# A sandwich block of linear attention and ternary feed-forward on 8 cores: prologue, first slots and epilogue in a new order

## The chip, the cores and the metric

The kernel runs on the 8 cores of one Trainium2 chip. Each core gets two of the sixteen sequences (1024 tokens of 256 values) and all weights, and works alone; nothing is exchanged. The metric is the device time of the slowest core in microseconds, the median of the runs.

## What is computed

The reference, cut to what matters (layernorm without weights is written `norm`; H is 16 heads of 16 values):

```python
def attn(x):                       # x: (16, 1024, 256)
    q = elu(x @ Wq.T) + 1; k = elu(x @ Wk.T) + 1; v = x @ Wv.T      # split into 16 heads
    kv_cumsum = cumsum(einsum('blhd,blhe->blhde', k, v), axis=1)
    out = einsum('blhd,blhde->blhe', q, kv_cumsum)
    denom = clip(einsum('blhd,blhd->blh', q, cumsum(k, axis=1)), 1e-06, None)
    return (out / denom[..., None]).reshape(B, L, 256) @ Wo.T

def ffn(x):                        # ternary(W) = sign(W) where |W| > 0.5 * mean|W|, else 0
    h = gelu(x @ ternary(W_fc).T)                                   # 256 -> 1024
    h = layernorm(h) * ln_w + ln_b
    return h @ ternary(W_proj).T                                    # 1024 -> 256

x = x + norm(attn(norm(x)))
x = x + norm(ffn(norm(x)))
```

## The kernel before

Bass, five instruction streams written by hand (`@block.sync`, `gpsimd`, `scalar`, `vector`, `tensor`), tied by semaphores. A tile is 128 tokens; a core has 16 tiles (TILES), 8 per sequence (TPB), in blocks of 4 (TB). `one_batch` runs once per sequence and yields one slot per tile. In slot t an engine works on three tiles at once: attention of tile t (scores in two halves, causal mask on VectorE for head pairs 2 and 3 and on GpSimd for 0 and 1, numerator from `probs` and `v_pad`, division by `den_rows` into `oT`, output product with `w_oT`, norm, residual: x1), `hidden_half` (256 to 1024) and GELU of tile t-1, and turning, splitting and `project_out` (1024 to 256) of tile t-2. One part of the next block's front (turn xn, project keys and queries, project values, turn keys) stands in each slot too. Products that need precision take their input as a sum of two fp32r parts (`_hi`, `_lo`): ScalarE copies the high part, VectorE subtracts it to get the low one. Row norms use `bn_stats`/`bn_aggr` on VectorE and a power of -0.5 on GpSimd. PSUM has eight banks: `bank_s[0..3]`, `bank_x[0..1]`, `bank_g0`, `bank_g1`.

Ahead of the slots stands the prologue: x of the first block and all weights are loaded (L239 to L250, one queue, in the order written), `first_norms`/`first_normalised` (L734, L746), the transposes `turn_xn` (L1010), `w_kqv_hi` by ScalarE (L504) and `w_kqv_lo` by GpSimd in three parts (L325), then `project_kq` for the two query parts (m = 2, 3) and the two key parts (0, 1), and `project_v`. The weights of the feed-forward part are made ternary on the way: `abs_sums` on ScalarE sums |W|, `total_abs` on TensorE adds over partitions, `cuts` gives the threshold, `below_cut` and `above_cut` on VectorE each pass over half a matrix. `centre_fc` multiplies the ternary W_fc by I - 1/D on TensorE, which takes the mean out ahead of the hidden product; `fc_out` copies it back. `sum_bias` and `spread_bias` put ln_b through W_proj. `keep_clock(n, bank)` (L1074) issues n matmuls of zeros whose result nobody reads. Behind the last slot stands the epilogue, written out for tiles 14 (n) and 15 (m), on each engine.

Order is the order of the code; `reached(engine, semaphore, count)` is a wait. A wait holds everything behind it on its engine.

## Time and profile before

| | us |
|---|---|
| median of the runs (269.85 to 279.32) | 270.09 |
| the profiled execution's own time | 267.58 |
| its span on the slowest core (core 6) | 265.8 |
| span of the fastest core (core 1) | 262.4 |
| TensorE busy, matmuls | 240.5 (90%) |
| VectorE busy | 193.8 (73%) |
| ScalarE busy | 152.2 (57%) |
| GpSimd busy | 128.0 (48%) |
| HBM read | 5.77 MB |

PE is TensorE's matmuls, PEld its weight loads, DVE VectorE, ACT ScalarE, POOL GpSimd, SP the queue that issues loads. Busy time is summed over the whole span; what an engine is worth at one place is read from the timeline there. The chain of work that ended last goes back from the last instruction, at each step to what released it. PEclk is the granted TensorE clock as a share of 2.4 GHz.

### The profile page before, as it was taken

How to read it: one execution, taken by the hardware profiler on the slowest of the kernel's cores; microseconds unless marked ns; L12 is line 12 of the kernel's file. 1: busy time of each engine (PE TensorE's matmuls, PEld its weight loads, DVE VectorE, ACT ScalarE, POOL GpSimd, SP SyncE). 2: the span in 40 equal slices, each digit the busy share in tenths (PEclk: the TensorE clock that was granted, in tenths of full speed). 3: DMA queues.
4: the chain of work that ended last, by engine and by line, in shares of the span. 5: the costliest groups of instructions: out<-in, count | busy, mean ns of one | idle time of the engine just before them, and what ended most of it. 6: DMA issues, size and time to landing. Idle time of an engine off the chain costs nothing.

```text
span 265.8 us, 6610 instructions; the slowest of 8 cores (262.4 to 265.8 us)
## 1 busy us (share of the span) xinstructions
PE 240.5 (90%) x1923; PEld 182.3 (69%) x1923; DVE 193.8 (73%) x458; ACT 152.2 (57%) x338; POOL 128.0 (48%) x243
## 2 busy tenths in 40 slices
PE   7679789999999989999989999999999999998890
PEld 2358456776878777687768686878686858776770
DVE  5246976756978865779898864679887786877673
ACT  0367823457558564696466756975574554644560
POOL 4161302543565554547494624264757283664235
PEclk9959979999999999999999999999999999999998
DMA  5996000000000000000000000000000000000001
GB/s 118 316 263 174 3 0 0 4 0 4 0 21 2 22 1 13 10 2 21 1 22 0 22 1 23 2 21 0 23 0 23 0 23 0 23 0 22 2 20 39
DMA packets 6642, 8.28 MB, mean 31 GB/s; under 512 B 592, under 2 KB 5968, under 8 KB 6608
## 3 DMA queue, kind: packets, MB, share of 16 engines
q1 hardware_dynamic: 6320, 7.61, 10.0%
q8 instruction: 16, 0.26, 0.4%
q10 hardware_dynamic: 288, 0.26, 0.3%
q14 instruction: 18, 0.15, 0.2%
HBM read 5.77 MB, written 2.10 MB: 30 GB/s over the span
## 4 chain that ended last, share of the span: by engine, by line
PE 56%; DVE 16%; issue 12%; ACT 5%; POOL 3%; DMA 3%; DVEq 3%; POOLq 0%; SPq 0%; ACTq 0%
PE ps L1026 9%; PE ps L1164 9%; PE ps L1205 7%; PE ps L1125 6%; PE ps L1318 5%; PE ps L1339 4%; DVE hid_u L801 3%; DMA k_tok<-w_kqv_t 3%; PE ps L1036 3%; PE ps L1154 3%; PE ps L1064 3%; ACT uT L381 2%; PE ps L1307 2%; DVEq L664 2%; PE ps L1351 2%
## 5 line engine op out<-in xcount | busy, mean ns | idle before, releaser
L338 POOL TENSOR_SCALAR_AFFINE_SELECT probs<-raw 128x256 f32<-128x256 f32 x64 | 31.4, 518 | 32.3 <-ACT raw L381 32.2
L472 ACT ACTIVATE hid_u<-ps,x_rstd 128x512 f32<-128x512 f32 x30 | 20.6, 688 | 27.9 <-PE ps L1125 27.7
L1205 PE MATMUL ps<-q_par,kT 32*128 32x256 f32 x256 | 31.7, 421 | 2.1 <-ACT raw L381 1.7
L1164 PE MATMUL ps<-w_projT,uT 128*128 128x256 f32 x240 | 31.7, 284 | 1.5 <-DVE uT L808 1.5
L1164 PEld LDWEIGHTS ps<-w_projT,uT 128*128 128x128 f32 x240 | 29.2, 188 | 4.5 <-issue 4.3
L312 POOL TENSOR_TENSOR ffn_rstd<-ffn_ve,minus_half 128x1 f32<-128x1 f32 x16 | 14.0, 877 | 37.4 <-DVE ffn_ve L814 37.4
L1205 PEld LDWEIGHTS ps<-q_par,kT 32*128 32x128 f32 x256 | 16.8, 183 | 15.9 <-issue 15.5
L785 DVE TENSOR_TENSOR probs<-ps,causal 128x256 f32<-128x256 f32 x64 | 24.1, 414 | 5.0 <-PE ps L1205 4.8
L801 DVE SCALAR_TENSOR_TENSOR hid_u<-hid_u,hid_neg_mean,ln_w_rows 128x512 f32<-128x512 f32 x30 | 24.9, 865 | 2.6 <-DVE hid_neg_mean L793 1.4
L381 ACT ACTIVATE uT<-ps 128x512 fp32r<-128x512 f32 x30 | 17.5, 601 | 11.5 <-PE ps L1154 11.2
L808 DVE TENSOR_TENSOR uT<-ps,uT 128x512 fp32r<-128x512 f32 x30 | 19.8, 683 | 4.8 <-ACT uT L381 3.7
L295 POOL TENSOR_TENSOR ln_ve<-ln_mv,eps_col 128x1 f32<-128x1 f32 x40 | 14.2, 355 | 18.7 <-DVE ln_mv L666 17.1
L381 ACT ACTIVATE raw<-ps 128x256 f32<-128x256 f32 x64 | 21.1, 382 | 3.3 <-PE ps L1205 3.2
L1154 PE MATMUL ps<-ident,hid_u 128*128 128x128 f32 x120 | 18.3, 278 | 4.9 <-DVE hid_u L801 4.4
L1125 PE MATMUL ps<-w_fcT,x1T_hi 128*128 128x512 f32 x64 | 22.6, 434 | 0.0
L1154 PEld LDWEIGHTS ps<-ident,hid_u 128*128 128x128 f32 x120 | 12.9, 141 | 10.6 <-issue 10.4
L1078 PE MATMUL ps<-idle_rows 128*128 128x512 bf16 x61 | 18.5, 445 | 1.7 <-POOL idle_rows L274 1.7
L1125 PE MATMUL ps<-w_fcT,x1T_lo 128*128 128x512 f32 x64 | 20.0, 394 | 0.0
L1318 PE MATMUL ps<-probs,v_pad 128*32 128x128 f32 x512 | 18.1, 284 | 0.7 <-ACT kq_neg L396 0.7
L1339 PE MATMUL ps<-w_oT,oT 128*128 128x256 f32 x64 | 16.6, 381 | 1.7 <-DVE oT L922 1.7
L497 ACT ACTIVATE hid_sq<-hid_u,hid_neg_mean 128x1024 f32<-128x1024 f32 x15 | 17.5, 1166 | 0.0
L298 POOL TENSOR_TENSOR ln_rstd<-ln_ve,minus_half 128x1 f32<-128x1 f32 x24 | 15.4, 643 | 3.7 <-POOL ln_ve L295 0.4
(157 smaller groups left out, 530.7 us busy)
## 6 DMA issues: line engine op xcount, KB each, us to landing
out<-out_sb SPq DMA_DIRECT2D x16, 128.0 KB, 1.7
x_all<-x SPq DMA_DIRECT2D x3, 512.0 KB, 12.4
hid_u<-w_fc_t SPq DMA_DIRECT2D x1, 1024.0 KB, 11.8
v_pad<-w_proj_t SPq DMA_DIRECT2D x1, 1024.0 KB, 16.7
k_tok<-w_kqv_t SPq DMA_DIRECT2D x1, 768.0 KB, 8.6
ln_w_rows<-ln_w SPq DMA_DIRECT2D x1, 512.0 KB, 12.4
x_all<-x ACTq DMA_DIRECT2D x2, 128.0 KB, 3.3
x_all<-x SPq DMA_DIRECT2D x2, 128.0 KB, 3.0
```

Of the source, the lines that this page charges most:

```text
L338: pl.affine_select(out=probs[:, j, h], in_=raw[:, i, 2 * h:2 * h + 2], compare_op=ALU.is_ge, fill=0.0, base=0, pattern=[[0, 2], [1, P]], c ...
L381: return sc.activation(dst, src, ACT.Copy)
L472: sc.activation(hid_of(n)[:, half * HALF_F:(half + 1) * HALF_F], ffn_bank(n)[half], ACT.Gelu, scale=x1_rstd[:, n % 4:n % 4 + 1], accum_out ...
L785: ve_.tensor_tensor(probs[:, j, h], bank_s[j][:, 2 * h * P:2 * (h + 1) * P].rearrange("p (e t) -> p e t", t=P), causal[:].unsqueeze(1).to_ ...
L801: ve_.scalar_tensor_tensor(u_of(n)[:, cols], hid_of(n)[:, cols], hid_neg_mean[:, n % 2:n % 2 + 1], ln_w_rows[:, cols], ALU.add, ALU.mult). ...
L1026: op = te.matmul(bank, w[:, a, cols], xT[:, a], start=i == 0, stop=i == len(parts) - 1)
L1125: op = te.matmul(ffn_bank(tiles - 1)[n], part[:, a], w_fcT[:, a, n * HALF_F:(n + 1) * HALF_F], start=i == 0, stop=i == 3)
L1154: op = te.transpose(ffn_bank(n)[half][:, c * P:(c + 1) * P], u_of(n)[:, f * P:(f + 1) * P], ident[:])
L1164: op = te.matmul(ffn_bank(n)[0][:, 0:D], uT_of(n, i)[:, c * P:(c + 1) * P], w_projT[:, c], start=i == 0 and c == 0, stop=i == 1 and c == F ...
L1205: op = te.matmul(bank_s[j][:, 2 * h * P:2 * (h + 1) * P], kT[rows, b, h, cols], q_par[rows, h, r].rearrange("p e t -> p (e t)"), start=Tru ...
L1318: op = te.matmul(bank_g0[rows, h * P:(h + 1) * P], v_pad[:, b, r, h * HH + 2 * j + e], probs[:, j, h, e], start=t == 0 and h == 0 and e == ...
L1339: op = te.matmul(bank_g1[:, 0:D], oT[:, a], w_oT[:, a], start=a == 0, stop=a == KH - 1)
```

## The change

It puts work in another order at three places and moves some of it to other engines. What is computed stays the same.

- Loads: the weights of keys, queries and values come as three DMAs, queries first; x of the second block is issued ahead of W_fc, W_o ahead of W_proj.
- ScalarE: a one-value Exp of `eps_col` before the first wait; `w_kqv_hi` in three copies, one ahead of the two `xnT_hi` copies; `abs_sums` of W_fc goes from ahead of the projections' evictions to behind `k_tok_out` in slot 0, that of W_proj to the end of slot 0; `w_o_means` stands between.
- VectorE: first norms in pairs of tiles; `w_kqv_lo` moves here from GpSimd; the mask of the first half of scores goes between the two scans; the ternary steps are spread around the oT of slots 0 and 1; the split of `xnT` goes behind x1.
- TensorE: the first transposes tile by tile; `w_kqv_lo` is waited for only at the third matmul; fillers: 22 become 19, of those in slots 0 and 1 (4, 3, 3, 3, 2) remain 8, 3 and 3, and the four in each of the last four slots go; the two centring products stand apart, one ahead of the first slot-1 output product, one among the key and query projections behind it.
- End: `project_out` of tile 13 is done in a half ahead of the last oT and a half behind the hidden product of tile 14, that of tile 14 in pieces between the transposes of tile 15; `hidden_half` of tile 15 goes ahead of the transposes of tile 14; the last addition goes from GpSimd to VectorE.

```diff
-            sp.dma_start(kqv_nat, w_kqv_t.rearrange("(a p) d -> p a d", p=P)).then_inc(kqv_loaded, 16)
+            for m in (1, 0, 2):
+                part = slice(m * D, (m + 1) * D)
+                sp.dma_start(kqv_nat[:, :, part], w_kqv_t[:, part].rearrange("(a p) d -> p a d", p=P)).then_inc(kqv_loaded[m], 16)
+            sp.dma_start(x_all[:, TB:2 * TB], x_blocks[0, 1]).then_inc(x_loaded[1], 16)
...
+            act.wait_ge(const_step, 1)
+            sc.activation(gelu_probe[:], eps_col[:, 0:1], ACT.Exp)
+
+            def w_hi_out(m):
+
+                act.wait_ge(kqv_loaded[m], 16)
+                part = slice(m * D, (m + 1) * D)
+                copy(w_kqv_hi[:, :, part], kqv_nat[:, :, part]).then_inc(w_hi_ready, 1)
+
+            w_hi_out(1)
             xnT_out(0, bank_g0, 0)
             xnT_out(1, bank_s[3], 0)
+            w_hi_out(0)
+            w_hi_out(2)
...
                         k_tok_out(1, bank_g1, 0, 0)
+                        act.wait_ge(k_ready, 1)
+                        w_o_means()
+                        abs_sums(0, fc_nat, fc_loaded, w_projT[:].rearrange("p c d -> p (c d)"))
                         widen_den(0, 0, False)
...
-            first_norms(0)
-            first_normalised(0)
+            for pair in range(2):
+                first_norms(0, pair)
+            for pair in range(2):
+                first_normalised(0, pair)
+            w_lo_of(1, 1)
             split_xnT(0, bank_g0, 0)
             split_xnT(1, bank_s[3], 0)
-            first_norms(1)
+            w_lo_of(0, 2)
+            w_lo_of(2, 3)
+            for pair in range(2):
+                first_norms(1, pair)
...
-            for h in range(KH):
-                sum_k(h, 0, 0)
+            sum_k(0, 0, 0)
+            mask_half(0, 0)
+            sum_k(1, 0, 0)
             multiply_qk(0, 0)
-            above_cut(0, 0, fc_nat, fc_flat)
-            mask_half(0, 0)
...
+                    if first and t == 0:
+                        above_cut(0, 0, fc_nat, fc_flat)
+                    if first and t == 1:
+                        above_cut(1, 0, proj_nat, proj_flat)
+                    if last and t == TPB - 1:
+                        split_x1T(T0 + t - 1)
...
-            keep_clock(22, bank_x[1])
+            keep_clock(19, bank_x[1])
             pe.wait_ge(consts_ready, 1)
-            turn_xn(0, bank_g0, 0, 0)
-            turn_xn(1, bank_s[3], 0, 0)
+            for r in range(TB):
+                reached(pe, xn_ready, r + 1)
+                for h, bank in enumerate((bank_g0, bank_s[3])):
...
             keep_clock(4, bank_x[1])
-            pe.wait_ge(w_lo_ready, 1)
+            pe.wait_ge(w_hi_ready, 1)
             project_kq(2, bank_s[0], 0)
...
                     if first and t == 0:
-                        denominators(bank_g0, 0)
-                        total_abs(1, bank_x[0])
+                        keep_clock(8, bank_g0)
+                        denominators(bank_x[0], 0)
                         pe.wait_ge(k_tok_ready, 1)
-                        keep_clock(3, bank_x[1])
-                        pe.wait_ge(den_read, 1)
+                        total_abs(0, bank_x[1])
...
                             project_kq(1, bank_s[3], ng)
                             sum_bias()
+                            centre_fc(1)
                             project_kq(2, bank_s[2], ng)
                             spread_bias()
+                            pe.wait_ge(fc_ready, 2 * KH)
...
             turn_x1(m)
+            hidden_half(0, m + 1)
+            hidden_half(1, m + 1)
             turn_u(0, n)
-            hidden_half(0, m + 1)
             turn_u(1, n)
-            hidden_half(1, m + 1)
-            project_out(n)
+            reached(pe, uT_lo_ready, 2 * (TILES - 3) + 2)
+            project_part(n, 0)
             turn_u(0, m)
+            project_part(n, 1, (0,))
             turn_u(1, m)
-            keep_clock(4, bank_g0)
-            project_out(m)
+            project_part(n, 1, (1,))
+            project_part(m, 0)
+            project_part(m, 1)
```

`project_part(n, i, halves)` is `project_out` for the high (i = 0) or low (i = 1) part of `uT` and for the halves named. In the rows below, `k_tok` in a weight copy is the buffer that holds the key, query and value weights at first, and `hid_u` that of W_fc.

ScalarE in the prologue, from its two x loads to the first eviction of a query projection. Before:

```order
L501 DMA x_all<-x 128x256 x2
L381 ACTIVATE w_kqv_hi<-k_tok 128x1536
L381 ACTIVATE xnT_hi<-ps 128x512 x2
L510 ACTIVATE probs,abs_sum<-hid_u 128x2048
L518 ACTIVATE kq_neg<-ps 128x512
```

After:

```order
L511 DMA x_all<-x 128x256 x2
L514 ACTIVATE gelu_probe<-eps_col 128x1
L391 ACTIVATE w_kqv_hi<-k_tok 128x2x256
L391 ACTIVATE xnT_hi<-ps 128x512 x2
L391 ACTIVATE w_kqv_hi<-k_tok 128x2x256 x2
L544 ACTIVATE kq_neg<-ps 128x512
L547 ACTIVATE kq_pos<-ps 128x512
```

One copy of 1536 columns became three of 512, two of them behind `xnT_hi`; a one-value Exp stands ahead, and the sum over W_fc (2048 columns) is gone from here.

VectorE in slot 0, from the writing of kT to the reciprocal of the denominators. Before:

```order
L864 SCALAR_TENSOR_TENSOR kT<-kq_neg,kq_pos 128x1024
L705 SCALAR_TENSOR_TENSOR k_sum<-ones,kT 128x512 x2
L714 TENSOR_TENSOR qk_sum<-qT,k_sum 128x1024
L774 SCALAR_TENSOR_TENSOR w_fcT<-hid_u,cut,hid_sq 128x1024
L785 TENSOR_TENSOR probs<-ps,causal 128x256 x2
L663 BN_STATS ln1_stats<-x_all 128x6
L666 BN_AGGR ln1_mv<-ln1_stats 128x2
L785 TENSOR_TENSOR probs<-ps,causal 128x256 x2
L750 TENSOR_SCALAR xn<-x_all,first_mv,first_rstd 128x256 x4
L719 TENSOR_SCALAR den<-ps 128x64
L726 RECIPROCAL den_inv<-den 128x64
```

After:

```order
L898 SCALAR_TENSOR_TENSOR kT<-kq_neg,kq_pos 128x1024
L726 SCALAR_TENSOR_TENSOR k_sum<-ones,kT 128x512
L806 TENSOR_TENSOR probs<-ps,causal 128x256 x2
L726 SCALAR_TENSOR_TENSOR k_sum<-ones,kT 128x512
L735 TENSOR_TENSOR qk_sum<-qT,k_sum 128x1024
L684 BN_STATS ln1_stats<-x_all 128x6
L687 BN_AGGR ln1_mv<-ln1_stats 128x2
L806 TENSOR_TENSOR probs<-ps,causal 128x256 x2
L740 TENSOR_SCALAR den<-ps 128x64
L747 RECIPROCAL den_inv<-den 128x64
```

The first mask (`probs`) went ahead of the second scan (`k_sum`), half a ternary matrix and the second block's normalisation (`xn`) left the stretch.

TensorE from behind the turn of x1 of tile 15 to the end. Before:

```order
L1154 MATMUL ps<-ident,hid_u 128x128 x4
L1125 MATMUL ps<-w_fcT,x1T_hi 128x512 x2
L1125 MATMUL ps<-w_fcT,x1T_lo 128x512 x2
L1154 MATMUL ps<-ident,hid_u 128x128 x4
L1125 MATMUL ps<-w_fcT,x1T_hi 128x512 x2
L1125 MATMUL ps<-w_fcT,x1T_lo 128x512 x2
L1164 MATMUL ps<-w_projT,uT 128x256 x16
L1154 MATMUL ps<-ident,kq_pos 128x128 x8
L1078 MATMUL ps<-idle_rows 128x512 x4
L1164 MATMUL ps<-w_projT,xnT_hi 128x256 x8
L1164 MATMUL ps<-w_projT,xnT_lo 128x256 x8
```

After:

```order
L1174 MATMUL ps<-w_fcT,x1T_hi 128x512 x2
L1174 MATMUL ps<-w_fcT,x1T_lo 128x512 x2
L1174 MATMUL ps<-w_fcT,x1T_hi 128x512 x2
L1174 MATMUL ps<-w_fcT,x1T_lo 128x512 x2
L1203 MATMUL ps<-ident,hid_u 128x128 x8
L1223 MATMUL ps<-w_projT,uT 128x256 x8
L1203 MATMUL ps<-ident,kq_pos 128x128 x4
L1223 MATMUL ps<-w_projT,uT 128x256 x4
L1203 MATMUL ps<-ident,kq_pos 128x128 x4
L1223 MATMUL ps<-w_projT,uT 128x256 x4
L1223 MATMUL ps<-w_projT,xnT_hi 128x256 x8
L1223 MATMUL ps<-w_projT,xnT_lo 128x256 x8
```

The hidden product of tile 15 (`x1T`) stands together and ahead of the turns of tile 14 (`hid_u`), the output product of tile 14 (`uT`) lies in three pieces between the turns of tile 15 (`kq_pos`), and the fillers (`idle_rows`) are gone.

## Rows read from the trace of the kernel before

**Rows 1.** Table of cores: span, mean granted clock.

```profile
core 1: 262.4 us, clock 0.979
...
core 6: 265.8 us, clock 0.976
```

**Rows 2.** Chain that ended last: start us, us, what. The first 21 us.

```profile
1.97 8.61 DMA k_tok<-w_kqv_t
...
11.94 1.49 ACT w_kqv_hi L381
13.57 1.27 POOL w_kqv_lo L325
15.09 5.46 PE ps L1026 x12
```

**Rows 3.** Timeline of PE: start us, us, engine, line, operation, tiles, [idle before].

```profile
1.73 7.64 PE L1078 MATMUL ps<-idle_rows 128*128 128x512 bf16 x22 [1.73 <-POOL idle_rows L274]
...
10.45 1.03 PE L1078 MATMUL ps<-idle_rows 128*128 128x512 bf16 x4
...
26.46 1.04 PE L1078 MATMUL ps<-idle_rows 128*128 128x512 bf16 x4
...
36.37 1.86 PE L1318 MATMUL ps<-probs,v_pad 128*32 128x128 f32 x32
...
59.89 0.62 PE L1125 MATMUL ps<-w_fcT,x1T_hi 128*128 128x512 f32 x2
```

**Rows 4.** Timeline of DVE on core 1.

```profile
36.00 0.42 DVE L922 TENSOR_TENSOR oT<-ps,den_rows 128x256 f32<-128x256 f32 x1 [1.30 <-ACT den_rows L381]
```

**Rows 5.** Timeline of DVE on core 6.

```profile
25.10 1.23 DVE L864 SCALAR_TENSOR_TENSOR kT<-kq_neg,kq_pos 128x1024 f32<-128x1024 f32 x1 [0.76 <-ACT kq_pos L521]
...
30.08 1.28 DVE L774 SCALAR_TENSOR_TENSOR w_fcT<-hid_u,cut,hid_sq 128x1024 fp32r<-128x1024 f32 x1
31.28 0.75 DVE L785 TENSOR_TENSOR probs<-ps,causal 128x256 f32<-128x256 f32 x2
31.94 0.42 DVE L663 BATCH_NORM_STATS2 ln_stats<-x_all 128x6 f32<-128x256 f32 x1
...
39.17 0.42 DVE L922 TENSOR_TENSOR oT<-ps,den_rows 128x256 f32<-128x256 f32 x1 [0.96 <-ACT den_rows L381]
```

**Rows 6.** Timeline of ACT on core 6.

```profile
13.33 1.07 ACT L381 ACTIVATE xnT_hi<-ps 128x512 fp32r<-128x512 f32 x2
...
27.26 1.91 ACT L510 ACTIVATE kq_pos<-v_pad 128x2048 f32<-128x2048 f32 x1
...
31.91 1.08 ACT L381 ACTIVATE k_tok<-ps 128x512 f32<-128x512 f32 x2
```

**Rows 7.** Stretches: length, busy us of each engine, PEclk, DMA share, GB/s.

```profile
0.00:6.50 6.50, 4.77 (x12) 1.74 (x13) 3.89 (x12) 0.00 (x0) 2.88 (x15) 1.00 0.56 115
0.00:8.20 8.20, 6.47 (x18) 2.40 (x19) 4.08 (x13) 0.00 (x0) 4.11 (x17) 1.00 0.63 155
14.00:15.00 1.00, 0.00 (x0) 0.00 (x0) 0.99 (x2) 1.00 (x2) 1.00 (x2) 0.56 1.24 231
35.00:36.00 1.00, 1.00 (x4) 0.25 (x4) 0.90 (x3) 0.20 (x1) 0.00 (x0) 0.50 0.00 0
```

**Rows 8.** Page, part 6: DMA issues, KB each, us to landing.

```profile
x_all<-x SPq DMA_DIRECT2D x3, 512.0 KB, 12.4
```

**Rows 9.** Timeline of the SP queue.

```profile
13.62 3.89 SPq L250 DMA_DIRECT2D x_all<-x  x2
```

**Rows 10.** Timelines of PE, DVE and POOL near the end.

```profile
248.28 0.38 PE L1133 MATMUL ps<-ident,x 128*128 128x128 f32 x2
...
259.67 0.48 DVE L829 SCALAR_TENSOR_TENSOR y<-ps,ffn_rstd,bias_rows 128x256 f32<-128x256 f32 x1 [0.80 <-POOL ffn_rstd L312]
...
262.19 0.73 DVE L671 TENSOR_SCALAR y_n<-y,end_mv,end_rstd 128x256 f32<-128x256 f32 x1 [0.85 <-POOL end_rstd L298]
...
263.06 0.72 POOL L318 TENSOR_TENSOR out_sb<-y_n,x 128x256 f32<-128x256 f32 x1 [0.29 <-DVE y_n L671]
```

More of the change, by code:

```diff
@@ L731, in split_xnT, with first_norms @@
                 ve_.tensor_tensor(xnT_lo[:, h], bank, xnT_hi[:, h], ALU.subtract).then_inc(xnT_lo_ready, 1)
-            def first_norms(b):
-                for r in range(TB):
+            def first_norms(b, pair):
+                for r in range(2 * pair, 2 * pair + 2):
                     if b == 0:
@@ L861, in _ @@
             op.then_inc(q_par_ready, 1)
+            for pair in range(2):
+                first_normalised(1, pair)
             dve.wait_ge(kq_exp, 2)
@@ L909, in one_batch @@
                         op.then_inc(w_o_ready, 1)
+                        cuts(0, bank_x[1])
+                        below_cut(0, 0, fc_nat)
                     if first and t == 1:
+                        above_cut(0, 1, fc_nat, fc_flat)
                         cuts(1, bank_x[0])
-                        ternary(1, 0, proj_nat, proj_flat)
+                        below_cut(1, 0, proj_nat)
                     if down:
@@ L915, in one_batch @@
                             split_uT(half, T0 + t - 2)
-                    if up:
+                    if up and not (last and t == TPB - 1):
                         split_x1T(T0 + t - 1)
@@ L1110, in spread_bias @@
                 pe.wait_ge(bias_pair_ready, 1)
-                te.matmul(bank_x[0][:, D:2 * D], ones[0:2, 0:P], bias_pair[:], start=True, stop=True).then_inc(bias_spread, 1)
+                te.matmul(bank_s[0][:, D:2 * D], ones[0:2, 0:P], bias_pair[:], start=True, stop=True).then_inc(bias_spread, 1)
             def hidden_half(n, tiles):
@@ L1163, in project_out, with project_part @@
                             reached(pe, ready, 2 * n + 2)
-                        op = te.matmul(ffn_bank(n)[0][:, 0:D], uT_of(n, i)[:, c * P:(c + 1) * P], w_projT[:, c],
+                        op = te.matmul(y_bank(n)[:, 0:D], uT_of(n, i)[:, c * P:(c + 1) * P], w_projT[:, c],
                                        start=i == 0 and c == 0, stop=i == 1 and c == FC - 1)
                 op.then_inc(y_done, 1)
+            def project_part(n, i, halves=(0, 1)):
+                for half in halves:
+                    reached(pe, uT_lo_ready if i else uT_hi_ready, 2 * n + half + 1)
+                    for c in range(half * (FC // 2), (half + 1) * (FC // 2)):
+                        op = te.matmul(y_bank(n)[:, 0:D], uT_of(n, i)[:, c * P:(c + 1) * P], w_projT[:, c],
+                                       start=i == 0 and c == 0, stop=i == 1 and c == FC - 1)
+                if i and halves[-1]:
+                    op.then_inc(y_done, 1)
             def score_half(h, n, g, ng, b, r, after_front):
```

193 lines of the change are left out of this document (102 added, 91 removed).

## The prediction

> **What bounds the kernel now.** I read the table of cores first: the slowest core spans 265.8 us and the fastest 262.4 [rows 1], so the time is that of one core's chain. Then the chain of work that ended last, in order of time. It has no single engine: up to 15 us it is a weight load, a table load, a copy and a subtraction, and only then TensorE [rows 2]. The page's busy table gives TensorE 90% of the span, but that is the steady state. In the first 60 us and the last 20 TensorE waits for others or runs at its lower clock. The steady slots in between keep their order (only a filler goes, below), so the sum is made of two stretches: from the start to the first hidden product of the feed-forward part, which starts at 59.89 us [rows 3], and from the last slot's output product to the end.
>
> Does time saved early reach the end? Core 1 writes its first oT at 36.00 us, core 6 at 39.17 [rows 4, 5]; their spans differ by 3.4 us [rows 1]. So 3.2 us early is worth about 3.4 at the end: one for one.
>
> All times below are on core 6, whose execution took 267.58 us (span 265.8 and 1.8 around it). The median of the runs is 270.09, 2.5 above that one execution; I take the gain off the median.
>
> **A: up to the first projection.** Now: the 768 KB of key, query and value weights are issued at 1.97 and land at 10.58; ScalarE loads its table (up to 11.94), copies all 1536 columns (1.49), GpSimd subtracts the first third (1.27), and TensorE starts at 15.09 [rows 2]. The change cuts the load in three, query part first, loads the table while nothing is there to do, copies a third (512 columns; two such copies of xnT_hi take 1.07 [rows 6]), and gives the subtraction to VectorE, whose result the first two matmuls don't need.
> When does the query part land? In order of issue it ends with 768 KB moved (512 KB of x before it), all three with 1280 KB. The rows show 115 GB/s up to 6.5 us, so 748 KB, and 155 GB/s up to 8.2, so 1271 KB; yet the whole was reported at 10.58, 2.4 us after 8.2 [rows 7, 2]. With the same 2.4 us behind 6.5 the query part lands at 8.9, key and value parts at about 9.8 and 10.6. Bounds: it can't land before x has (about 4 us), and I know no reason for later than 10.6.
> Of the Trainium skill, "DMA: Bandwidth & Descriptors" (Anatomy of one DMA) gives a DMA about 2.0 us plus its bytes at 436 GB/s. By that, an estimate, 768 KB would take 3.8 us where this trace has 8.6 for it, so the trace disagrees; three pieces paid one after another would come at about 6.6, 9.2 and 11.8, and TensorE would start at the same time as in my sum, because of what follows.
> The other input of the first projection is the turned x. Norms in pairs let the first two tiles through early, and 19 fillers of 0.35 us end at 8.3 instead of 9.4 (22 take 7.64 [rows 3]); the eight transposes, about 1.0, then end at 9.4. ScalarE: third of weights 8.97 to 9.6, two xnT_hi copies to 10.65, TensorE starts at 10.75. With the part landing anywhere up to 8.7 it would be 10.6. The VectorE subtractions (0.65 each) end in time. Gain 15.09 - 10.75 = **4.3**.
>
> **B: projections.** Now 15.09 to 26.46, in which the first twelve matmuls take 5.46 us: the granted clock, 0.56 over the us from 14, has fallen to its lower level of 1.2 GHz [rows 2, 7] after TensorE had nothing to do from 10.45 + 1.03, so 11.5 [rows 3]. The rest, twelve more and 24 of half the width, takes 26.46 - 20.55 = 5.9 [rows 3], so about 2.8 a dozen and 0.3 for the small product between. After the change TensorE pauses from 10.2 to 10.75 only; I take full clock: 3 x 2.8 = 8.4, end at 19.2. Gain 11.4 - 8.4 = **3.0**. ScalarE's two other copies of weights and its evictions fit between.
>
> **C: to the first oT.** VectorE: the second block's norms (its x is issued ahead of the 1 MB now) and four normalisations fill the wait for k; kT is written at 18.2 to 19.4, 7 us earlier than at 25.10 [rows 5]. Scores start at 19.5. The first mask (0.75 for two [rows 5]) now stands between the two scans, so the second half of scores needn't wait for both scans, the product and the ternary step (1.28 [rows 5]). Then two waits come last together. (i) VectorE reaches the norm of the second batch's first tile at 24; that x lands 12.4 us after an issue at about 13.6 [rows 8, 9], so 26.0; norm (0.42 [rows 5] and some 0.2) and mask 0.75 end at 27.4. (ii) ScalarE has, behind the raw copies (to 22.8), k_tok 1.1 and the absolute sum 1.9 [rows 6], and between them the two w_o means, 0.8 by the width of k_tok's copies: to 26.6, and TensorE totals it before the numerator: 27.0. So the numerator starts at 27.4, where it starts at 36.37 now [rows 3]. From there to oT it takes 39.17 - 36.37 = 2.8 now, with the numerator at the lower clock (1.86 us [rows 3]); after, TensorE needs less, but VectorE has den, reciprocal, w_o, cuts and the first ternary step ahead of oT. I take 2.7: oT at 30.1, against 39.17 [rows 5]. The eight fillers hide behind the wait for qk_sum; removed ones leave pauses of 0.3 to 0.5 us. Now 26.46 to 39.17 is 12.7; after, 19.2 to 30.1 is 10.9. Gain **1.8**.
>
> **D: first oT to 59.89.** VectorE now has half a ternary matrix (1.28 [rows 5]) and its first step (0.7) behind oT, and the xnT split behind x1, but no longer ahead of x1 and the mask. By the same durations the block's first key projection starts at 37.3, oT of the second tile at 41.8, its output product at 42.8 (one of the two centring products stands ahead of it, as now). The last ternary half ends at 45.8, and sum_bias waits 0.6 us for it at 45.4, which it doesn't now; then the second centring product (1.1) stands in the projections. First hidden product at 51.4: 21.3 us behind oT instead of 20.7. Loss **0.6**.
> Sum of A to D: 4.3 + 3.0 + 1.8 - 0.6 = **8.5**, or 59.89 - 51.4.
>
> **E: last four slots.** Four fillers a slot go. VectorE's centring ends later than they do, so they cost nothing now and their loss gains nothing. **0**.
>
> **F: the end.** Half of project_out(13) now fills the wait for oT, so x1's turn, which starts at 248.28 behind all sixteen products [rows 10], can start at 247.5; its x1 is there by then. hidden(15) comes straight behind it, ahead of the turns of tile 14: about 0.7 earlier. ScalarE does both GELUs of tile 15 first, so the mean of tile 15 comes about 1.3 earlier. But half of that is lost: ScalarE's square sum of tile 14 stands ahead of the copies of tile 15, and y(14) now starts behind the variance of tile 15 (at 257.7), so y(15) starts at 259.0 where it starts at 259.67 [rows 10]: 0.7. The last addition moves to VectorE: 0.42 (as oT [rows 5]) and 0.15 to issue, in place of 0.72 and 0.14 on GpSimd [rows 10]: 0.3. y_n(15) stays at 0.73, since GpSimd's other addition still runs beside it. Gain **1.0**, between 0.3 and 2.
>
> Sum: 8.5 + 1.0 = 9.5; the profiled execution would take 258.1, and the median 270.09 - 9.5 = **260.6 us**.
>
> **The rivals.** R1, the query part lands no earlier than the whole does now, 10.6: TensorE starts at 12.4, 1.7 later, and after a pause of 2.2 us may run a dozen matmuls at the lower clock, 2.65 more: 262.3 to 265.0. For it: one stream of bytes, and 8.6 us for a load that follows x at 4 us is no steady rate. Against it: bytes of the query part are through at 6.5.
> R2, the load of x for the second batch becomes the wait that ends last. It stands behind 768 rows of 1 KB where 256 of 3 KB were. If it lands at 29 instead of 26, the numerator starts 2.6 later: 263.2. Against: the same bytes.
> R3, fewer fillers, more of the lower clock in the first three slots. Now 35 to 36 us stand at 0.50 [rows 7], after short pauses, and the numerator takes 1.86 [rows 3], twice its time at the full clock less what overlaps. One such stretch of 3 us costs 0.8 to 1.6, two to three up to 5: to 265.6.
> R4, slower than before: without four fillers a slot TensorE falls to 1.2 GHz in the last four slots (45 us), or stays there from the prologue on. At that level a dozen matmuls cost 5.46 instead of 2.8, so every us of TensorE work on the chain costs another. Over the 9.5 us gained it decides once 9.5 us of such work run low; four slots with 5 us each would give 260.6 + 20 = 281. Against: TensorE works over nine tenths of these slots, and the pause a filler covers is under 1 us.
>
> **How the numbers follow.** Forecast 0.64 (258 to 262.3, its own range), R1 0.13, R2 0.09, R3 0.11, R4 0.03. The measurement of this kernel tells about 2% from no change, 5.4 us: below 264.7 is faster. R1 lies below it but for its clock case (0.02), R2 lies below it, R3 half. Faster 0.64 + 0.11 + 0.09 + 0.04 = 0.88, less 0.01 for what I don't see; slower 0.03; same the rest, 0.10. Below, the best case of every bound (y(15) 1 us earlier, no low clock at all, 1.5 us) gives 257.5. Range 257.5 to 264.7.
>
> **What would show it.** In the profile after: first w_hi copy at about 9.0 with the table load near 2.6; first projection at 10.7 (right up to 11.2); granted clock 1.00 from 14 to 20; projections end at 19.2; numerator at 27.4, oT at 30.1; a pause of 0.6 ahead of sum_bias; first hidden product at 51.4; the steady slots shifted but as long; the mean of tile 15 1.3 and y(15) 0.7 earlier against their slot. It is wrong if the first weight copy waits to 10.6, if the clock rows show 0.5 for more than 4 us in all, or if the gain at the first hidden product isn't there at the end.

## The result, and the profile after

The changed kernel takes 273.47 us (median, 272.86 to 273.90) where the kernel before, beside it, takes 269.97 (268.26 to 279.32), a ratio of these medians of 1.013. Executions of one kernel fall into a faster and a slower state, and between the faster ones the ratio is 1.0188, 95% interval 1.0132 to 1.0244. It is slower by 1 to 2%, where the measurement tells about 2% from no change; 260.6 was forecast.

The page of the changed kernel, slowest core:

```profile
span 272.3 us, 6595 instructions; the slowest of 8 cores (269.8 to 272.3 us)
...
PE 251.2 (92%) x1899; PEld 194.3 (71%) x1899; DVE 196.9 (72%) x462; ACT 154.1 (57%) x341; POOL 126.5 (46%) x243
...
PEclk9997586888887688888887688899999999999997
```

TensorE is busy for 251.2 us instead of 240.5 with the same products and fewer fillers. The row PEclk says why: from its fourth slice on it stands mostly at 8, and at 9 again only from the 27th on. The stretches of core 1 (length, TensorE busy, clock, DMA share, GB/s) answer to [rows 7]:

```profile
14.00:15.00 1.00, 1.00 (x6) 1.00 0.91 229
17.00:18.00 1.00, 1.00 (x10) 0.94 1.11 393
18.00:20.00 2.00, 1.65 (x15) 0.81 1.06 376
35.00:36.00 1.00, 1.00 (x10) 0.81 0.00 0
60.00:100.00 40.00, 39.49 (x322) 0.79 0.03 8
175.00:180.00 5.00, 5.00 (x60) 0.88 0.01 3
180.00:200.00 20.00, 18.83 (x161) 1.00 0.04 15
```

The clock is 1.00 at 14 us, where it was 0.56, falls to 0.81 within the microsecond from 17, and comes back within the five from 175. 0.81 of 2.4 GHz is 1.95 GHz, a third level that the kernel before didn't show in its profiled execution. (Its 0.50 from 35 to 36 us in [rows 7] is the lower level, 1.2 GHz.)

The table of cores (it answers to [rows 1]):

```profile
core 1: 272.3 us, clock 0.864
...
core 3: 269.8 us, clock 0.873
```

TensorE's timeline on core 1 (start us, us, engine, line, operation, tiles, [idle before]), which answers to [rows 3]:

```profile
1.73 6.42 PE L1126 MATMUL ps<-idle_rows 128*128 128x512 bf16 x19 [1.73 <-POOL idle_rows L287]
...
10.47 0.70 PE L1074 MATMUL ps<-xnT_hi,w_kqv_hi 128*128 128x512 f32 x2 [0.35 <-ACT xnT_hi L391]
...
26.95 0.56 PE L1119 MATMUL ps<-abs_sum,ones 128*128 128x1 f32 x2 [0.32 <-ACT w_projT L531]
27.44 1.93 PE L1371 MATMUL ps<-probs,v_pad 128*32 128x128 f32 x32
...
49.67 1.22 PE L1154 MATMUL ps<-w_projT,ln_b_parts 128*2 128x256 f32 x8
...
55.88 0.69 PE L1174 MATMUL ps<-w_fcT,x1T_hi 128*128 128x512 f32 x2
```

ScalarE at the start of core 1, which answers to the table load and copy in [rows 2], and VectorE's first oT, which answers to [rows 4, 5]:

```profile
2.62 1.28 ACT L514 ACT_TABLE_LOAD   x1 [2.62 <-POOL headblock L293]
...
8.04 0.63 ACT L391 ACTIVATE w_kqv_hi<-k_tok 128x512 fp32r<-128x512 f32 x1 [3.92 <-DMA k_tok<-w_kqv_t]
9.24 1.08 ACT L391 ACTIVATE xnT_hi<-ps 128x512 fp32r<-128x512 f32 x2 [0.57 <-PE ps L1136]
```

```profile
30.57 0.42 DVE L956 TENSOR_TENSOR oT<-ps,den_rows 128x256 f32<-128x256 f32 x1 [1.27 <-ACT den_rows L391]
```

The first projection starts at 10.47 (before 15.09), the first numerator at 27.44 (36.37), the first oT at 30.57 (39.17). At the first hidden product, 55.88 (59.89), half of the gain is already gone.

### The profile page after: what moved, and what is told of

It reads as the page before. It is cut to its first block, busy times and chain, and to the rows that moved or that the text cites. A ratio compares the mean times of both kernels' runs of the same rounds, so it can differ in the third digit from the quotient of the medians.

```text
span 272.3 us, 6595 instructions; the slowest of 8 cores (269.8 to 272.3 us)
## 1 busy us (share of the span) xinstructions
PE 251.2 (92%) x1899; PEld 194.3 (71%) x1899; DVE 196.9 (72%) x462; ACT 154.1 (57%) x341; POOL 126.5 (46%) x243
## 4 chain that ended last, share of the span: by engine, by line
PE 70%; DVE 12%; issue 8%; ACT 5%; POOL 2%; DVEq 1%; ACTq 1%; POOLq 0%
PE ps L1213 10%; PE ps L1074 8%; PE ps L1174 8%; PE ps L1265 7%; PE ps L1371 7%; PE ps L1395 5%; PE ps L1203 5%; PE ps L1084 3%; PE ps L1126 3%; PE ps L1360 3%; DVE hid_u L822 2%; PE ps L1112 2%; PE ps L1407 2%; PE ps L1060 2%; PE ps L1182 1%
## 5 line engine op out<-in xcount | busy, mean ns | idle before, releaser
L349 POOL TENSOR_SCALAR_AFFINE_SELECT probs<-raw 128x256 f32<-128x256 f32 x64 | 37.7, 614 | 35.1 <-ACT raw L391 34.7
L1265 PE MATMUL ps<-q_par,kT 32*128 32x256 f32 x256 | 29.6, 475 | 0.4 <-DVE kT L898 0.4
L1213 PEld LDWEIGHTS ps<-w_projT,uT 128*128 128x128 f32 x208 | 27.3, 207 | 3.7 <-issue 3.7
L1174 PE MATMUL ps<-w_fcT,x1T_hi 128*128 128x512 f32 x64 | 24.6, 468 | 1.2 <-DVE x1T_lo L841 1.2
L1203 PE MATMUL ps<-ident,hid_u 128*128 128x128 f32 x120 | 18.8, 293 | 5.7 <-DVE hid_u L822 5.5
L1265 PEld LDWEIGHTS ps<-q_par,kT 32*128 32x128 f32 x256 | 14.9, 205 | 12.7 <-issue 12.7
L308 POOL TENSOR_TENSOR ln_ve<-ln_mv,eps_col 128x1 f32<-128x1 f32 x40 | 11.9, 297 | 23.6 <-DVE ln_mv L687 22.8
L1371 PE MATMUL ps<-probs,v_pad 128*32 128x128 f32 x512 | 20.0, 304 | 0.4 <-ACT kq_neg L406 0.4
L1395 PE MATMUL ps<-w_oT,oT 128*128 128x256 f32 x64 | 19.4, 432 | 0.0
L1371 PEld LDWEIGHTS ps<-probs,v_pad 128*32 128x32 f32 x512 | 14.9, 120 | 2.7 <-issue 0.7
L850 DVE SCALAR_TENSOR_TENSOR y<-ps,ffn_rstd,bias_rows 128x256 f32<-128x256 f32 x16 | 7.7, 484 | 12.3 <-PE ps L1213 9.4
## 6 DMA issues: line engine op xcount, KB each, us to landing
hid_u<-w_fc_t SPq DMA_DIRECT2D x1, 1024.0 KB, 11.5
```

The costliest lines, as they stand in the source:

```text
L349: pl.affine_select(out=probs[:, j, h], in_=raw[:, i, 2 * h:2 * h + 2], compare_op=ALU.is_ge, fill=0.0, base=0, pattern=[[0, 2], [1, P]], c ...
L1174: op = te.matmul(ffn_bank(tiles - 1)[n], part[:, a], w_fcT[:, a, n * HALF_F:(n + 1) * HALF_F], start=i == 0, stop=i == 3)
L1203: op = te.transpose(ffn_bank(n)[half][:, c * P:(c + 1) * P], u_of(n)[:, f * P:(f + 1) * P], ident[:])
L1213: op = te.matmul(y_bank(n)[:, 0:D], uT_of(n, i)[:, c * P:(c + 1) * P], w_projT[:, c], start=i == 0 and c == 0, stop=i == 1 and c == FC - 1)
L1265: op = te.matmul(bank_s[j][:, 2 * h * P:2 * (h + 1) * P], kT[rows, b, h, cols], q_par[rows, h, r].rearrange("p e t -> p (e t)"), start=Tru ...
L1371: op = te.matmul(bank_g0[rows, h * P:(h + 1) * P], v_pad[:, b, r, h * HH + 2 * j + e], probs[:, j, h, e], start=t == 0 and h == 0 and e == ...
```

## The experiments

Eighteen runs were made, in five groups on four chips, each group beside the kernel before. e9 and e13 are the changed kernel unaltered, and e10, e11, e12, e14 and e16 repeat e7, e5, e8, e7 and e2. "Free" is the median of the executions without a held pair.

| group | kernel | executions | median us | held pairs | free, us |
|---|---|---|---|---|---|
| A, chip 1 | before | 19 | 269.43 | 5 of 76 | 269.18 |
| | e1 end only | 11 | 268.67 | 5 of 44 | 268.37 |
| | e2 start only | 6 | 274.37 | 18 of 24 | none |
| | e3 late projection | 5 | 274.15 | 4 of 20 | 262.84 |
| | e4 gap filled | 12 | 275.38 | 10 of 48 | 268.40 |
| B, chip 2 | before | 15 | 269.98 | 8 of 60 | 269.57 |
| | e5 late, full clock | 6 | 260.99 | 0 of 24 | 260.99 |
| | e6 no start fillers | 8 | 273.27 | 8 of 32 | 260.91 |
| | e7 pause | 6 | 260.55 | 0 of 24 | 260.55 |
| | e8 late loads | 10 | 266.96 | 0 of 40 | 266.96 |
| C, chip 1 | before | 17 | 269.39 | 4 of 68 | 269.07 |
| | e9 changed kernel | 4 | 259.78 | 0 of 16 | 259.78 |
| | e10 pause | 6 | 260.60 | 0 of 24 | 260.60 |
| | e11 late, full clock | 7 | 262.29 | 4 of 28 | 262.25 |
| | e12 late loads | 12 | 267.22 | 0 of 48 | 267.22 |
| D, chip 3 | before | 11 | 280.43 | 15 of 44 | 269.20 |
| | e13 changed kernel | 6 | 273.32 | 24 of 24 | none |
| | e14 pause | 6 | 260.90 | 0 of 24 | 260.90 |
| | e15 no slot fillers | 5 | 274.71 | 20 of 20 | none |
| | e16 start only | 6 | 275.15 | 23 of 24 | none |
| E, chip 4 | before | 11 | 270.20 | 6 of 44 | 269.39 |
| | e17 pause later | 6 | 260.46 | 0 of 24 | 260.46 |
| | e18 pause filled | 6 | 260.65 | 0 of 24 | 260.65 |

### Which part of the change does it

**e1** is the kernel before with the new end alone (project_out and hidden_half of the last tiles, no fillers in the last four slots, the last addition on VectorE). **e2** is the opposite: the changed kernel with the old end.

> The kernel before with the new end alone (last additions, pieces of the output product, no fillers in the last four slots); prologue and first slots as before. Theory P (the clock falls to 0.81 because the start now runs TensorE at full clock without a pause): mean granted clock stays at 0.97 to 0.98, and the time is 270 - 1 = 269. Rival R4 of the prediction (missing fillers in the last four slots): a clock below 1 in the slots from 210 us on, and a time above 270.

> The changed kernel with the old end and the four fillers back in each of the last four slots. Theory P: granted clock 0.81 from about 18 us to about 177, mean 0.87, time 273.5 + 1 = 274.5. Rival (the end is what lowers the clock): mean 0.98, time 261.5.

e1 is 0.4% faster (ratio 0.9962, interval 0.9929 to 0.9995) and no more often held than the kernel before. e2 had 18 of 24 pairs held. The start brings the stretch at 0.81; the missing fillers of the last slots do not.

Core 6 of e1 near its end, TensorE and VectorE (answers to [rows 10]):

```profile
247.68 0.41 PE L1147 MATMUL ps<-ident,x 128*128 128x128 f32 x2
```

```profile
258.96 0.48 DVE L838 SCALAR_TENSOR_TENSOR y<-ps,ffn_rstd,bias_rows 128x256 f32<-128x256 f32 x1
...
261.47 0.73 DVE L680 TENSOR_SCALAR y_n<-y,end_mv,end_rstd 128x256 f32<-128x256 f32 x1 [0.84 <-POOL end_rstd L308]
262.38 0.42 DVE L1018 TENSOR_TENSOR out_sb<-y_n,x 128x256 f32<-128x256 f32 x1 [0.17 <-DVE y_n L680]
```

The turn of x1 starts at 247.68 (before 248.28), y(15) at 258.96 (259.67), and the last addition, of 0.42 us, ends at 262.80 (263.78). The last oT stands at 243.23 here and at 243.07 before, so against that point the three come 0.76, 0.87 and 1.14 us earlier.

### Is it TensorE's unbroken load at full clock

**e3** holds the first projection back, so that TensorE rests:

```diff
             keep_clock(4, bank_x[1])
-            pe.wait_ge(w_hi_ready, 1)
+            pe.wait_ge(w_lo_ready, 3)
             project_kq(2, bank_s[0], 0)
```

**e4** is the kernel before, its pause from 11.5 to 15.1 us filled:

```diff
-            keep_clock(4, bank_x[1])
+            keep_clock(18, bank_x[1])
             pe.wait_ge(w_lo_ready, 1)
```

> The changed kernel, with one wait changed: the first projection waits for all three low parts of the weights, so TensorE pauses from 10.1 to about 12.7 instead of 0.35 us. Theory P: on most cores the clock is 0.5 for about 3 us in the projections or stays at 1.00, 0.81 is not reached or reached in fewer runs; time 256.5 + 1.8 + 2.3 to 5 = 261 to 263 where it isn't. Rival F (the eight fillers and the dense first slot do it) and rival D (VectorE and ScalarE work beside the projections does it): 0.81 as before, time 274 to 277.

> The kernel before with 14 more fillers in the pause of TensorE from 11.5 to 15.1, and nothing else. Theory P: the projections run at full clock on all cores, then the clock falls to 0.81 as in the changed kernel: 270 - 2.6 + 13 to 15 = 280 to 282, mean clock 0.87. Rivals F and D: no 0.81, since neither slot 0 nor the other engines' work is changed: the low-clock stretch of 14 to 21 is gone and the time is 270 - 2.6 = 267.5.

In e3 the projections start 12.7 to 14.1 us into the program, after a pause of 2.57, and part of them runs at 1.2 GHz:

```profile
14.00:16.00 2.00, 2.00 (x6) 0.50 1.01 293
```

Four of 20 pairs were held, and the two free executions took 262.51 and 263.16. In e4 it was 10 of 48, more than the 5 of 76 of the kernel before, far fewer than e2's 18 of 24. No core of either profile shows a stretch at 0.81. e4's time, 275.38 us, or 268.40 free, is neither theory P's 280 to 282 nor the rivals' 267.5. Neither run settles it.

**e5** is e3 with the pause filled (`keep_clock(16)` ahead of the same wait). **e6** is the changed kernel without the 19 and the 4 idle matmuls of the start.

> The changed kernel, its first projection held back as in e3_late_projection (until the last low half of the weights is made, about 12.7 to 14.1 us), but the pause is filled with 12 more idle matmuls, so that TensorE comes to the projections at 2.4 GHz and unbroken. Theory P (the clock of 0.81 comes from TensorE's load at full clock without a break from 1.7 us to the end of the projections): as in the changed kernel about three quarters of the core pairs at 0.81, 273 to 275 us. Rival Q (it comes from the projections lying as early as 10.5 us, all cores within 0.4 us of each other, beside the loads): the projections are as late as in e3_late_projection, so at most a fifth of the pairs at 0.81, and the executions without it at 261 to 263 us.

> The changed kernel without its 23 idle matmuls ahead of and behind the first transposes; projections still start at about 10.5 us, but at 1.2 GHz, since TensorE rests until 8 us. Theory P (load without a break from 1.7 us): TensorE's load begins at 8 us only and its first microseconds are at the lower clock, so the clock of 0.81 appears on at most a fifth of the pairs, and the executions without it show 261 to 264 us (before 270; the slower first projections cost 1 to 3 us against 260.6). Rival Q (the projections' early place, whatever went ahead): about three quarters of the pairs at 0.81, 274 to 277 us.

e5's TensorE is unbroken from 1.7 us on, yet none of 24 pairs was held, and no core of its profile shows 0.81. The changed kernel had no execution on this chip, so e5 can't say what it would have done here. e6's TensorE does nothing for the first 7.5 us, and six of its eight executions still had a pair held, 8 of 32 pairs. The kernel before, beside it, had 8 of 60, so the count alone says little. The profile says more: the clock of the four cores of one die fell at 21 to 22 us, right behind their projections, and that of the other four stayed. One core of each die:

```profile
core 3: 271.2 us, clock 0.878
core 4: 258.9 us, clock 0.987
```

Theory P, an unbroken load from 1.7 us on, isn't needed for the fall, by e6. Whether it is enough stays open here (see e12 below).

### Does the place of the projections count, or what lies beside them

**e7** adds one wait, ahead of the third projection. (The expectations call the two projections ahead of it those of the keys; they are those of the queries.) **e8** holds the late loads back.

```diff
             project_kq(3, bank_s[1], 0)
             pe.wait_ge(w_hi_ready, 2)
+            pe.wait_ge(kq_halved, 2)
             project_kq(0, bank_s[2], 0)
```

```diff
+            sp.wait_ge(kq_done, 4)
             sp.dma_start(fc_nat.rearrange("p (a f) -> p a f", a=KH),
```

> The changed kernel with one more wait: the third projection (first of the queries) starts when ScalarE has read both projections of the keys, a rest of TensorE of about 1.3 us at 13.3 us; the clock of the projections may stay at 2.4 GHz. Theory P: the break comes ahead of the point where 0.81 set in (17 to 19 us), so it appears on at most a fifth of the pairs; executions without it at 260 to 263 us, since kT and the scores come 1.3 us later at most. Rival Q: three quarters of the pairs stay at 0.81, 274 to 275 us. A result between the two says that both the length of the load and its place count.

> The changed kernel with the loads of w_fc, w_o, w_proj and all later x held back until the fourth projection is done (16 us), so that the DMA engines rest from about 12 us to 16 us, ahead of the point where 0.81 set in. Rival S (the transfers at 300 GB/s a core beside the projections are what takes the clock down with TensorE's load): at most a fifth of the pairs at 0.81; theories P and Q (TensorE's load alone): three quarters of the pairs at 0.81. The time itself says little, since oT and the first hidden product wait some 4 to 6 us longer for their weights: 275 to 281 us with 0.81, 261 to 267 us without.

Neither was held in 24 and 40 pairs. e7 took 260.55, close to the 260.6 that was forecast for the whole change. But the changed kernel itself had not run on that chip, so it was run beside them on chip 1:

> The changed kernel once more, on the same chip as the next three. On the chip of the first runs its clock went to 0.81 on three quarters of the core pairs. If that belongs to the kernel, as theory Q has it (early projections beside the loads), it does so here too, 273 to 275 us. Rival chip: the share depends on the chip at hand, and the runs without it in e5, e7 and e8 say nothing; then this one runs at 258 to 260 us with at most a fifth of the pairs at 0.81.

> The changed kernel with the rest of TensorE of about 1.3 us after the projections of the keys, as e7_pause_after_keys. Theory Q with a break that counts: at most one pair in twenty at 0.81, 260 to 262 us. Rival chip: the same share of 0.81 as e9_changed_again.

> The changed kernel with its projections held back by 2.6 us behind idle matmuls, unbroken at 2.4 GHz, as e5_late_full_clock. Theory Q (the place of the projections counts, not whether the load is unbroken): at most one pair in twenty at 0.81, 260 to 262 us. Theory P (an unbroken load at full clock is enough): three quarters of the pairs at 0.81, 273 to 275 us. Rival chip: the same share as e9_changed_again.

> The changed kernel with the late weights and the later x loaded only from 16 us on, as e8_late_loads. Rival S (transfers beside the early projections are part of it): at most one pair in twenty at 0.81, 266 to 268 us. If TensorE alone does it: three quarters of the pairs at 0.81, 275 to 281 us. Rival chip: the same share as e9_changed_again.

The changed kernel, word for word, took 259.78 us: ratio 0.9642, interval 0.9602 to 0.9682, none of 16 pairs held. Rival chip can't be right as it was put, since this was the chip on which e2 had 18 of 24. Its profile shows what both have in common. Its cores:

```profile
core 2: 256.5 us, clock 0.992
...
core 4: 258.3 us, clock 0.974
```

and the stretches of core 6:

```profile
18.00:20.00 2.00, 1.61 (x15) 0.82 1.12 338
...
22.00:26.00 4.00, 4.00 (x29) 0.81 0.23 75
26.00:30.00 4.00, 3.45 (x44) 0.81 0.00 0
30.00:60.00 30.00, 26.75 (x183) 0.98 0.01 2
60.00:100.00 40.00, 38.23 (x336) 1.00 0.04 11
```

The clock fell here as well, between 17 and 19 us and on all eight cores; but it came back 5 to 15 us later instead of 160. So there are two steps: the fall, which the start of this kernel brings about in each of its profiled executions, and how long it lasts, which changes from one time to another. A mean clock over the whole execution shows only the long ones. In e11's profile too all eight cores fell, at 20 to 21 us, as much later as its projections. In those of e7 and e10 none did. The same stretch of core 6 in e11, e10 and e5:

```profile
21.00:25.00 4.00, 3.66 (x33) 0.81 0.53 185
```

```profile
21.00:25.00 4.00, 3.68 (x31) 1.00 0.45 153
```

```profile
21.00:25.00 4.00, 3.31 (x30) 1.00 0.54 175
```

Two things follow. Later projections alone don't keep the clock, since e11, later but unbroken, fell beside e10, which did not. And the chip has a part in the fall too: e5 is e11's kernel on chip 2 and fell on no core. So a kernel that doesn't fall counts fully only where the changed kernel, or one as dense, ran beside it.

### Who decides how long it lasts, and does the pause hold

**e13** is the changed kernel, **e14** is e7, **e16** is e2, all on a third chip. **e15** is the changed kernel without the idle matmuls behind the fall:

```diff
-                    if first and t == 1:
-                        keep_clock(3, bank_g0)
                     score_half(1, T0 + t, g, ng, b, r, has_front(t - 1, last))
                     if first and t == 0:
-                        keep_clock(8, bank_g0)
                         denominators(bank_x[0], 0)
```

> The changed kernel a third time. Theory T (the fall to 0.81 at 17 to 18 us belongs to this kernel's start; whether it lasts 5 to 15 us or 160 us is decided by the chip's condition at the time): the fall is in the profile on most cores; the time is 259 to 261 us or 272 to 275 us in nearly all executions. Rival U (what the kernel left at its end, with the next execution close behind it, decides the length): as in e9, 259 to 261 us, while e16 shows 272 to 275 us.

> The changed kernel with the rest of 1.3 us behind the projections of the keys (e7, e10). Theory T: no fall to 0.81 in the profile and 259.5 to 262 us, also where e13 is held. If the rest only shortened the fall, the profile shows 0.81 at 17 to 20 us on some cores.

> The changed kernel without the 8 and the 3 idle matmuls of the first two slots, which lie behind the fall (from 22.3 us on). Rival L (the load behind the fall decides how long it lasts): fewer pairs held at 0.81 than in e13, or none. Theory T: the same share as e13, and the fall at 17 to 18 us on most cores; executions that are not held take 259 to 263 us, since TensorE rests longer ahead of its numerators.

> The changed start with the old end, e2 again, which had 18 of 24 pairs held and 274.4 us. Theory T: like e13, plus 1 us of the old end: 260 to 262 us or 273 to 276 us. Rival U: three quarters of the pairs held whatever e13 shows.

This is the comparison that decides, since both ran beside each other. The changed kernel was held in 24 of 24 pairs, 273.32 us; with the one wait more none of 24 was held, 260.90 us, and the kernel before, beside them, had 15 of 44. The PEclk rows of the two pages, e13 and e14:

```profile
PEclk9998686888887788888887688899999999999997
```

```profile
PEclk9999689999999999999999999999999999999997
```

and the same two stretches of core 6 of both:

```profile
17.00:18.00 1.00, 1.00 (x10) 0.81 1.09 362
20.00:22.00 2.00, 2.00 (x20) 0.81 1.00 296
```

```profile
17.00:18.00 1.00, 1.00 (x7) 1.00 1.03 352
20.00:22.00 2.00, 1.99 (x19) 1.00 1.02 321
```

The pause itself, on core 1 of e14 (the idle time stands in brackets):

```profile
14.94 0.71 PE L1074 MATMUL ps<-xnT_hi,w_kqv_hi 128*128 128x512 f32 x2 [1.43 <-ACT kq_pos L547]
```

A pause of 1.43 us is worth 12.4. The transfers beside the projections are alike in both (362 and 352 GB/s from 17 to 18 us), so they don't bring the fall by themselves. Rival L, as far as it means the fillers, falls: 20 of 20 pairs of e15 were held. Rival U falls: e13 and e16, with the new end and the old, were held alike. Theory T stands: on chips 1 and 3 the fall belongs to the start, and its length follows the chip and the time, not the kernel's end and not the fillers behind the fall. What in the chip decides it stays open.

### What in the pause does it

**e17** puts the wait behind the fourth projection (`pe.wait_ge(kq_halved, 4)` ahead of `project_v(0, ...)`), **e18** puts `keep_clock(6, bank_x[1])` ahead of e7's.

> The changed kernel with the rest of about 1.3 us behind the projections of keys and queries (at 16.1 us) in place of behind the keys alone (13.3 us). If any break of the projections ahead of 17 us keeps the clock: no pair held, no 0.81 in the profile, 260 to 262 us. If the place counts (5.6 us of unbroken projections are already enough): 0.81 in the profile on some cores, and some pairs held, which take 272 to 275 us.

> The changed kernel with the wait behind the projections of the keys, as e7, but 6 idle matmuls (1.3 us) in it, so that TensorE doesn't rest while the projections are spread in the same way. If TensorE must rest: 0.81 in the profile on most cores as in the changed kernel. If the idle matmuls, whose operands are constants, count for less than the projections: no 0.81 and no pair held, 260 to 262 us.

No pair was held in either, and no core of either profile shows 0.81. In e18 TensorE didn't rest (core 0):

```profile
13.33 1.47 PE L1126 MATMUL ps<-idle_rows 128*128 128x512 bf16 x6
```

This fits the reading that TensorE needn't rest, that products of zeros in that place do as well as a pause, and that what has to be spread is the projections. It isn't shown: the changed kernel had no execution on this chip, and beside these two stands only the kernel before (6 of 44 held). By e5's profile an unbroken start doesn't fall on every chip.

## Why the prediction was wrong, step by step

The steps of the sum can be read where the clock came back early: core 6 of e9, TensorE and the first oT. This core had no stretch at 0.50; it spans 256.8 us, where e9's slowest, core 4, spans 258.3.

```profile
10.48 0.70 PE L1074 MATMUL ps<-xnT_hi,w_kqv_hi 128*128 128x512 f32 x2 [0.35 <-ACT xnT_hi L391]
...
19.64 0.83 PE L1265 MATMUL ps<-q_par,kT 32*128 32x256 f32 x8 [0.39 <-DVE kT L898]
...
26.97 0.40 PE L1119 MATMUL ps<-abs_sum,ones 128*128 128x1 f32 x2 [0.32 <-ACT w_projT L531]
27.31 1.26 PE L1371 MATMUL ps<-probs,v_pad 128*32 128x128 f32 x32
...
46.19 1.10 PE L1154 MATMUL ps<-w_projT,ln_b_parts 128*2 128x256 f32 x8 [0.62 <-DVE w_projT L795]
...
51.67 0.63 PE L1174 MATMUL ps<-w_fcT,x1T_hi 128*128 128x512 f32 x2
```

```profile
29.57 0.42 DVE L956 TENSOR_TENSOR oT<-ps,den_rows 128x256 f32<-128x256 f32 x1 [0.25 <-ACT den_rows L391]
```

- **A** held: first projection at 10.48 (forecast 10.75). The query part came earlier than forecast: the first copy starts at 8.04 on core 1 of the changed kernel, not at 8.97, but nothing is gained by it, because the turned x comes last, as the sum had it. R1 is refuted. (The Trainium skill's figure that the prediction gives under A, in "DMA: Bandwidth & Descriptors", Anatomy of one DMA, is fitted to DMAs that GpSimd issues. These loads are issued on the SP queue, and each 256 KB part took 6.7 us to landing, in the median of core 1.)
- **B** was near in its size. The projections end at 19.25, 0.39 ahead of the first score (forecast 19.2): 8.8 us instead of 11.4, a gain of 2.6 where 3.0 was forecast. Its words "I take full clock" are where the prediction failed; see below.
- **C**: numerator at 27.31 (27.4), oT at 29.57 (30.1). Of the two waits that were to come last together, only the second did: total_abs waits for ScalarE's absolute sum to 26.97 and the numerator follows. The x of the second batch was no wait, so R2 is refuted. From the end of the projections to oT it is 10.3 us, a gain of 2.4 where 1.8 was forecast.
- **D**: first hidden product at 51.67 (51.4), with the forecast pause ahead of sum_bias of 0.6 (0.62 in the row). In the held profile that pause is gone, since TensorE itself is late: 49.67 without a wait. From oT it is 22.1 us, a loss of 1.4 where 0.6 was forecast: what C gained too much D gave back.
- **E** held, by e1. **F**: against the last oT y(15) came 0.87 us earlier (0.7 forecast) and the end 1.14 (1.0); e1's free executions are 0.8 us below those of the kernel before (268.37 and 269.18), where 1.0 was forecast.
- Together: e9 is 269.39 - 259.78 = 9.6 us faster than the kernel before on its chip. 9.5 was forecast. That it fits to 0.1 us is in part luck: A to D came to 4.6, 2.6, 2.4 and -1.4, against 4.3, 3.0, 1.8 and -0.6, 8.2 in all for 8.5.
- The lower end of the range: 260.6 less the 1 and the 1.5 us that are named for it is 258.1, not 257.5.

The step that failed is the clock behind B, and with it R4. I let TensorE have two levels and asked only when it would fall to 1.2 GHz for want of work. In this program it fell to 1.95 GHz while TensorE was at work, in the middle of the projections that come 4.6 us earlier and at full clock on all eight cores, and stayed there for as long as 160 us. R4 named a clock that falls "from the prologue on", but as a matter of missing fillers, at 1.2 GHz, with a chance of 0.03; by e2 the stretch came with the new start, by e14 a break in its projections keeps it away, and by e1 the missing fillers of the end had no part. Its price, 20 us for four slots, was also another one. The right one is the difference of e13 and e14, 12.4 us, or of the held and the free executions of the changed kernel, 273.47 - 259.78 = 13.7. A sign of it stood in the runs of before: one of the three shown took 279.32 us, 9.2 above their median, while the profiled execution gave 267.58 and has no stretch at 0.81. In the five groups every execution of the kernel before of 276 us or more has a held pair, and none of 271 or less has one. I worked the whole sum from that one execution, and did not ask what the slower one had met and whether the change would make it the usual case.

R3 came about in part, and at the price that it named. Cores 1 and 7 of the changed kernel and core 4 of e9 stood at 0.50 for over 6 us, beyond the 4 us that were named as a sign of being wrong. What it costs is read from e14, where no core shows 0.81:

```profile
core 2: 257.0 us, clock 0.997
core 3: 258.0 us, clock 0.987
core 4: 259.7 us, clock 0.981
```

Core 2 has no such stretch, core 3 one of some 3 us and core 4 one of some 7 us: 1.0 and 2.7 us.

The Trainium skill states the rule that bears on this, in "TensorE: Matmul & The Clock Gate" (Part 1, Seeing it yourself): a limiter takes the whole die to 13/16 of the clock, 1.95 GHz, once a third core of the die runs dense matmuls, holds it there while the load lasts, and is not tripped by operands that are all zero. By it the kernel before and the changed one would both run at 1.95 GHz. The profiled execution of before has no stretch at 0.81, which speaks against it; the 279.32 us should have made it a rival all the same. The level agrees (0.81), so does the place (the fall on core 1 lies in the value projections, with all eight cores at work), and so do the zeros: the fillers from 1.73 to 8.15 us on core 1 bring no fall, and e18 fits. Two points do not. Pairs of cores are held, not dies: in the second execution of the changed kernel cores 0 and 1 span 256.7 and 255.6 us at a clock of 0.99 and cores 2 and 3 of the same die 268.9 and 270.0 at 0.88 and 0.87. And the load does not decide its length: TensorE is busy for 18.8 of 20 us from 180 on, at 1.00, and the kernel before, dense through the same slots, was held in 5 of 76 pairs on one chip and in 15 of 44 on another.

What stays open: why projections in two pieces are let pass while TensorE is just as dense over the following 200 us; what the chip has to do with the fall itself (e5 against e11); and whether the transfers beside the projections take part. With the loads held back (e8, e12) none of 88 pairs was held, and in e12's profile two cores of eight fell, after the loads had come back (core 4):

```profile
12.00:16.00 4.00, 4.00 (x18) 1.00 0.00 0
20.00:24.00 4.00, 3.81 (x28) 0.81 0.90 249
```

against eight of eight in e9 on the same chip. Since TensorE's load is as unbroken in e12 as in e9, and six cores kept the clock, an unbroken load isn't enough by itself: theory P falls on that side too. It points to the transfers as a part of the cause, but e8's form never ran where the changed kernel was held, and it costs 7 us of late weights.

## What to carry to other kernels

Read the times before the profile: where one execution in several is some per cent above the others, look for a clock level that the profiled one doesn't show, and give the chance that the change makes it the rule a price of its own. When a start-up phase on all cores is made denser and earlier, put a short break between its groups of products (here one wait on work that is under way, which costs about 0.8 us: 260.60 against 259.78) and count held executions on more than one chip; a gain or loss from a few executions on one chip may be that of the chip. The version with the wait is the one to keep: 260.55, 260.60 and 260.90 us on three chips, ratios 0.9690, 0.9681 and 0.9671 to the kernel before.

## What the runs showed of the hardware that was not expected

- A third level of TensorE's clock, 0.81. By the mean clock it is held by pairs of cores: in no execution was one core of a pair under 0.93 and the other above. In the profiles of the changed kernel it lasts either 5 to 15 us or some 160 us, from the same place. Other lengths exist: in one execution of the kernel before, of 289.99 us, the four cores of one die had a mean clock of 0.79 to 0.81, so nearly all of it lay at that level or below. On chip 1 the same start gave 18 held pairs of 24 at one time and the whole kernel none of 16 at another; on chip 3 it was 24 of 24.
- A fall that costs 0.19 of the clock costs 5% of the time: in the held stretch TensorE's share of busy time rises (39.5 of 40 us from 60 us on, against 38.2 on core 6 of e9), and its pauses shrink.
- 512 KB of x and then 256 KB of weights were ready at 6.8 to 8.2 us, by core. The three parts of the weights took 6.7 us to landing each, in the median, against 8.6 for the 768 KB in one piece, which landed at 10.58: the first third of the load was there 2.4 us or more ahead of that.
